# One slot of a windowed attention loop in another order on TensorE: scores first, product with V behind them, projection unit in two halves

## The edit

In a slot, TensorE now does: scores; the product with V of the slot two before (it was the slot before); transposes of heads 0 and 1 of the slot before; in four slots of a chunk the transposes of a block of x, now into `o_bank`, once the result there has been read; the first half of the projection unit; transposes of heads 2 and 3; the second half. The bank `o_bank` is thus shared by x and the product with V, with new waits on both. ScalarE and VectorE take their work in an order that goes with it: the unit is copied out at the start of the next slot, the normalisation lies between the maxima, one copy of transposes between the exponentials. The plan of which unit belongs to which slot is shifted. The work itself is the same, but for a drain that is one slot longer at the end.

```diff
-PLAN = {0: ["Q2"], 1: ["Q3"], 2: ["X0", "O"], 3: ["X1", "V0"], 4: ["X2", "V1"], 5: ["X3", "K0"], 6: ["O"],
-        7: ["K1"], 8: ["K2"], 9: ["K3"], 10: ["O"], 11: ["V2"], 12: ["V3"], 13: ["Q0"], 14: ["O"], 15: ["Q1"]}
+PLAN = {0: ["Q2"], 1: ["Q3"], 2: ["O"], 3: ["V0"], 4: ["V1"], 5: ["V2"], 6: ["O"], 7: ["K0"], 8: ["K1"],
+        9: ["K2"], 10: ["O"], 11: ["K3"], 12: ["V3"], 13: ["Q0"], 14: ["O"], 15: ["Q1"]}
+X_SLOT = 2
 ...
+                    if done and done[0] in "KQ":
+                        keep(*done, 1 - half)
                     if s % GROUPS == 1 and not (first and q == 0):
                         att_split(c * CB - 1 + q, (q + 1) % 2, previous_out(c, first, last, q))
-                    for t, kind, i, u, hi_no in us:
-                        if t == s and kind in "KQ":
-                            high(kind, i, u, hi_no, 1 - half)
+                    if has_previous:
+                        copy_even(n - 1, 1 - parity, 0, keys_before)
+                    exponential(n, parity, 0, keys)
+                    if x_in_slot(s, last) is not None:
+                        x_split(c, x_in_slot(s, last))
+                    exponential(n, parity, 1, keys)
+                    if has_previous:
+                        copy_even(n - 1, 1 - parity, 2, keys_before)
+                    exponential(n, parity, 2, keys)
+                    exponential(n, parity, 3, keys)
 ...
                     has_previous = not (first and s == 0)
-                    keys, keys_before = seen(phase, s), seen(phase, s - 1)
+                    done = unit_in(c, first, last, s - 1)
+                    if done and done[0] == "O":
+                        finish_out((s - 1) // GROUPS, half, c * CB - 1 + (s - 1) // GROUPS, done[2])
+                    elif done and done[0] in "VW":
+                        finish(*done, 1 - half)
                     if has_previous:
                         invert(n - 1, 1 - parity)
-                        copy_odd(n - 1, 1 - parity, 1, keys_before)
-                    for t, kind, i, u, hi_no in us:
-                        if t == s and kind == "X":
-                            finish(kind, i, u, hi_no, 1 - half, c + 1)
                     maximum(n, parity, 0, keys)
                     maximum(n, parity, 1, keys)
+                    if not (first and s < 2):
+                        normalise(n - 2, parity, (s - 2) % GROUPS, ((s - 2) // GROUPS) % 2)
+                    if has_previous:
+                        copy_odd(n - 1, 1 - parity, 1, keys_before)
+                    maximum(n, parity, 2, keys)
+                    maximum(n, parity, 3, keys)
+                    if x_in_slot(s, last) is not None:
+                        dve.wait_ge(x_high, c * CB + x_in_slot(s, last) + 1)
+                        x_rest(x_in_slot(s, last), o_bank, x_free)
                     if has_previous:
                         copy_odd(n - 1, 1 - parity, 3, keys_before)
-                    maximum(n, parity, 2, keys)
 ...
-            def product(dst, stat_hi, stat_lo, mov_hi, mov_lo):
-
-                for t in range(KT):
+            def product(dst, stat_hi, stat_lo, mov_hi, mov_lo, part):
+
+                for t in part:
                     nc.tensor.matmul(dst, stat_hi(t), mov_hi(t), start=(t == 0), stop=False)
                     nc.tensor.matmul(dst, stat_hi(t), mov_lo(t), start=False, stop=False)
                     last = nc.tensor.matmul(dst, stat_lo(t), mov_hi(t), start=False, stop=(t == KT - 1))
                 return last
 
 ...
+            def turn_x(i, bank):
+                for t in range(KT):
+                    last = nc.tensor.transpose(bank[:, t * P:(t + 1) * P], x_in[:, i, t * P:(t + 1) * P], ident[:, :])
+                return last
+
+            WHOLE, EARLY, LATE = range(KT), range(KT // 2), range(KT // 2, KT)
 ...
+            def begin(kind, i, u, c, q):
+
+                pe.wait_ge(unit_free, u)
+                if kind == "V":
+                    pe.wait_ge(x_free, c * CB + i + 1)
+                elif kind == "K":
+                    pe.wait_ge(x_free, c * CB + CB)
+                elif kind == "O":
+                    pe.wait_ge(att_low, c * CB + q)
+                elif kind == "W":
+                    pe.wait_ge(wf_loaded, 16)
+
             def step(c, half, first, last_step, phase):
-                us = units(c, first, last_step)
                 for s in range(SLOTS):
                     n, parity, q, g = c * SLOTS + s, s % 2, s // GROUPS, s % GROUPS
                     has_previous = not (first and s == 0)
-                    if s > 0:
-                        q1, g1, half1 = (s - 1) // GROUPS, (s - 1) % GROUPS, half
-                    else:
-                        q1, g1, half1 = CB - 1, GROUPS - 1, 1 - half
+                    q2, half2 = ((s - 2) // GROUPS, half) if s > 1 else (CB - 1, 1 - half)
                     keys, keys_before = seen(phase, s), seen(phase, s - 1)
+                    score(n, c, q, g, half, phase, keys)
+                    x_before = x_in_slot(s - 1, last_step)
+                    if x_before is not None:
+                        pe.wait_ge(x_free, c * CB + x_before + 1)
+                    if not (first and s < 2):
+                        attend(n - 2, parity, q2, (s - 2) % GROUPS, half2, seen(phase, s - 2))
                     if has_previous:
                         turn(n - 1, 1 - parity, 0, keys_before)
                         turn(n - 1, 1 - parity, 1, keys_before)
-                    for t, kind, i, u, _ in us:
-                        if t == s and kind == "X":
-                            unit(kind, i, u, None, c + 1)
-                    score(n, c, q, g, half, phase, keys)
+                    if x_in_slot(s, last_step) is not None:
+                        i = x_in_slot(s, last_step)
+                        pe.wait_ge(att_done, count(n - 1))
+                        pe.wait_ge(normed, (c + 1) * CB + i + 1)
+                        turn_x(i, o_bank).then_inc(x_turned, 1)
+                    mine = unit_in(c, first, last_step, s)
+                    if mine:
+                        begin(*mine, c, q)
+                        unit(mine[0], mine[1], EARLY)
                     if has_previous:
                         turn(n - 1, 1 - parity, 2, keys_before)
                         turn(n - 1, 1 - parity, 3, keys_before)
-                    for t, kind, i, u, _ in us:
-                        if t == s and kind != "X":
-                            unit(kind, i, u, c * CB - 1 + q, c + 1)
-                    if has_previous:
-                        attend(n - 1, 1 - parity, q1, g1, half1, keys_before)
+                    if mine:
+                        unit(mine[0], mine[1], LATE).then_inc(unit_done, 1)
 ...
             last_slot = BLOCKS * GROUPS - 1
+            attend(last_slot - 1, 0, CB - 1, GROUPS - 2, 1, END)
             for h in range(HG):
                 turn(last_slot, 1, h, END)
             attend(last_slot, 1, CB - 1, GROUPS - 1, 1, END)
-            unit("O", 0, UNIT0 + (CHUNKS - 1) * len(FULL) + len(step_units(False, True)), BLOCKS - 1, None)
+            begin("O", 0, UNIT0 + (CHUNKS - 1) * len(FULL) + len(step_units(False, True)), CHUNKS, 0)
+            unit("O", 0, WHOLE).then_inc(unit_done, 1)
```

More of the change, by code:

```diff
@@ L83 @@
 FULL = step_units(False, False)
-WITH_HI = "X"
-HI_FULL = sum(k in WITH_HI for _, k, _ in FULL)
 def preln_block_kernel(nc, x, wq, bq, wk, bk, wv, bv, wo, bo, wf, bf, out):
@@ L194, in preln_block_kernel @@
         unit_high = sem("unit_high")
+        x_turned = sem("x_turned")
+        x_high = sem("x_high")
+        x_free = sem("x_free")
         unit_free = sem("unit_free")
@@ L228, in preln_block_kernel, with unit_in, x_in_slot @@
         UNIT0 = len(HEAD_START) - 1
-        HI0 = sum(u[0] in WITH_HI for u in HEAD_START)
         def units(c, first, last):
-            lst, hi = [], 0
             base = UNIT0 + c * len(FULL) + (1 if first else 0)
[L235 to L238, removed]
+            return [(s, kind, i, base + j) for j, (s, kind, i) in enumerate(step_units(first, last))]
+        def unit_in(c, first, last, s):
+            if s < 0:
+                return None if first else ("Q", 1, UNIT0 + c * len(FULL) - 1)
+            return next(((kind, i, u) for t, kind, i, u in units(c, first, last) if t == s), None)
+        def x_in_slot(s, last):
+            return s - X_SLOT if not last and 0 <= s - X_SLOT < CB else None
         def out_unit(c, first, last, s):
-            return next(u for t, kind, _, u, _ in units(c, first, last) if t == s and kind == "O")
+            return next(u for t, kind, _, u in units(c, first, last) if t == s and kind == "O")
         def steps(eng, step):
@@ L339, in step @@
                 us = units(c, first, last)
-                for s, kind, i, u, _ in us:
-                    if kind == "X" and i == CB - 1:
-                        sp.wait_ge(unit_done, u + 1)
+                for s, kind, i, u in us:
```

(114 more changed lines are left out.)

## The program it belongs to

```python
x = x + attention(layernorm(x))      # q, k, v, o projections 512 x 512 with biases
x = x + ffn(layernorm(x))
# attention, per head (dh = 32):
scores = q @ k.T * dh ** -0.5 + where(|i - j| <= 128, 0, -inf)
out = softmax(scores) @ v
# ffn: q_input = clip(round(x / (max|x| / 127))), q_weight = ternary(weight); out = q_input @ q_weight.T * scales + bias
```

## Baseline

| what | value |
|---|---|
| median of 3 runs | 1743.62 us (1743.27 to 1747.84) |
| profiled execution, its own time | 1747.21 us |
| its span in the trace | 1745.4 us |
| TensorE (PE) busy | 1691.0 us, 97% |
| VectorE (DVE) busy | 1257.5 us, 72% |
| ScalarE (ACT) busy | 1113.6 us, 64% |
| GpSimd (POOL) busy | 274.8 us, 16% |
| granted TensorE clock, mean | 0.988 |

### One profiled run, no edit

One profiled execution on the slowest core, in us unless ns is written; L12 is line 12 of the kernel. 1 busy time (PEld: TensorE's weight loads), 2 busy tenths in 40 slices (PEclk: granted clock), 3 DMA queues, 4 the chain that ended last, 5 costly groups with the idle time before them and its releaser, 6 DMA issues.

```text
span 1745.4 us, 47127 instructions
## 1 busy us (share of the span) xinstructions
PE 1691.0 (97%) x15366; PEld 1224.3 (70%) x15377; DVE 1257.5 (72%) x3907; ACT 1113.6 (64%) x2955; POOL 274.8 (16%) x467
## 2 busy tenths in 40 slices
PE   7999999999999999999999999999999999997698
PEld 6677777777777777777777777777777777765454
DVE  5677777767777767777677776777677776677677
ACT  2566666666666656666666656666666666665497
POOL 1011111111111111111111111111211111111100
PEclk9999999999999999999999999999999999998799
DMA  4000101010100101010010101001010101012296
GB/s 169 25 26 26 50 14 50 26 50 14 50 26 26 50 16 50 26 38 26 26 50 22 42 27 45 19 26 50 26 44 19 50 26 38 26 50 74 93 373 252
DMA packets 48666, 93.09 MB, mean 53 GB/s; under 512 B 4512, under 2 KB 4512, under 8 KB 48416
## 3 DMA queue, kind: packets, MB, share of 16 engines
q1 hardware_dynamic: 48416, 89.93, 15.1%
HBM read 56.37 MB, written 33.55 MB: 52 GB/s over the span
## 4 chain that ended last, share of the span: by engine, by line
PE 93%; DVE 3%; issue 2%; ACT 1%; DMA 0%; POOL 0%; DVEq 0%; POOLq 0%; SPq 0%; ACTq 0%
PE bank L954 22%; PE bank L876 14%; PE bank L878 13%; PE bank L877 13%; PE bank L941 12%; PE bank L971 11%; PE bank L1025 3%; PE bank L958 2%; PE bank L887 2%; PE bank L1022 1%; PE bank L1015 1%; DVE probs L726 1%; DMA probs<-in_L_attn_wk_dram 0%; DVE xt_lo L621 0%; ACT probs L547 0%
## 5 line engine op out<-in xcount | busy, mean ns | idle before, releaser
L547 ACT ACTIVATE probs<-probs,neg_max 128x384 f32<-128x384 f32 (+1 forms) x1024 | 609.1, 597 | 70.7 <-DVE neg_max L726 66.9
L726 DVE CUSTOM_DVE_ANT_0 probs<-bank,mask 128x384 f32<-128x384 f32 (+1 forms) x1024 | 510.3, 535 | 82.7 <-PE bank L941 82.1
L533 ACT COPY probs_t<-bank 128x384 f32<-128x384 f32 (+1 forms) x512 | 238.2, 465 | 480.0 <-PE bank L954 479.4
L954 PE MATMUL bank<-ident,probs 128*128 128x128 f32 x2944 | 440.0, 284 | 11.6 <-issue 6.9
L954 PEld LDWEIGHTS bank<-ident,probs 128*128 128x128 f32 x2944 | 316.0, 142 | 189.4 <-issue 119.3
L712 DVE COPY probs_t<-bank 128x384 f32<-128x384 f32 (+2 forms) x512 | 311.3, 608 | 76.9 <-PE bank L954 66.1
L941 PE MATMUL bank<-keys_t,queries_t 32*128 32x384 f32 (+2 forms) x2304 | 233.6, 484 | 0.8 <-DVE v L630 0.8
L971 PE MATMUL bank<-probs_t,v 128*32 128x128 f32 x5888 | 216.0, 279 | 9.4 <-issue 5.3
L463 POOL COPY spread<-inv_sum 128x128 f32<-128x128 f32 x256 | 74.6, 291 | 922.2 <-DVE inv_sum L716 612.8
L971 PEld LDWEIGHTS bank<-probs_t,v 128*32 128x32 f32 x5888 | 146.9, 110 | 98.1 <-issue 92.1
L547 ACT ACTIVATION_READ_ACCUMULATOR probs<-probs,neg_max 128x1 f32 x1024 | 192.4, 188 | 0.0
(11 more groups left out here) (113 smaller groups left out, 2295.8 us busy)
## 6 DMA issues: line engine op xcount, KB each, us to landing
x_in<-in_L_attn_x_dram SPq DMA_DIRECT2D x16, 1024.0 KB, 5.5
x_res<-in_L_attn_x_dram SPq DMA_DIRECT2D x64, 256.0 KB, 2.7
out_dram<-x_res SPq DMA_DIRECT2D x64, 256.0 KB, 2.1
out_dram<-v SPq DMA_DIRECT2D x32, 512.0 KB, 6.1
x_early<-out_dram SPq DMA_DIRECT2D x24, 512.0 KB, 5.5
keys_t<-out_dram SPq DMA_DIRECT2D x8, 512.0 KB, 7.2
probs<-in_L_attn_wk_dram SPq DMA_DIRECT2D x1, 1024.0 KB, 7.8
probs_t<-in_L_attn_wv_dram SPq DMA_DIRECT2D x1, 1024.0 KB, 10.4
```

The costliest lines, as they stand in the source:

```text
L533: nc.scalar.copy(probs_t[:, parity, h * WIN + keys[0] * P:h * WIN + keys[1] * P], t_bank[0][:, keys[0] * P:keys[1] * P]).then_inc(out_even, 1)
L547: nc.scalar.activation(probs[:, j, cols], probs[:, j, cols], ACT.Exp, bias=neg_max[:, j:j + 1], scale=-1.0, accum_out=row_sum[:, j:j + 1]) ...
L726: nc.vector.tensor_tensor_reduce(out=probs[:, j, cols], in0=scores[h][:, cols], in1=mask[:, cols], scale=-SCALE, scalar=FAR, op0=ALU.add, ...
L954: last = nc.tensor.transpose(t_bank[h % 2][:, j * P:(j + 1) * P], probs[:, parity * HG + h, j * P:(j + 1) * P], ident[:, :])
```

## Forecast, written ahead of the run

The prediction took TensorE's own stream to bound the loop. From 1743.6 us it took off 38 for the saved tile switches and added 6 for x transposes waiting on normalisation, giving 1712 us, between 1685 and 1760.

## Timing with the edit

Run time went down by 1.5%.

The change made the kernel faster: 1717.3 us (median of 4, 1716.25 to 1720.61) against 1743.97 us (1743.27 to 1747.84), a ratio of 0.9846 with a 95% interval of 0.9826 to 0.9866: a gain of 1.5%, clear of the noise and below 2%. The forecast was 1712 us with a range of 1685 to 1760.

What follows compares the result with a forecast made beforehand.

Steps and rivals of the forecast that it cites:

- The main cause: In each TensorE slot, tile size changes three times instead of four, saving one switch of about 0.15 us.
- The size per slot: One tile switch less saves about 0.15 us in each of 256 slots, 38 us in all.
- That unit and transposes change over nearly free: Inside the projection unit, transposes and second half keep the full tile, so both were expected to start nearly free.
- The cost of the shared bank: In 64 slots, x transposes wait for VectorE's normalisation: 0.1 us each allowed, 6 us in all.
- the premise that what VectorE waits for costs nothing: In the loop, TensorE hardly idles, so waits of VectorE or ScalarE cost nothing; only TensorE's own stream counts.
- The rival by copies: Raised after the result, at the second transposes pair: its 0.80 us before came from waiting for a copy; no chance given.

## Review

### Why the prediction was right, and where its terms were off

**The main cause held: one change of tile size less in each slot.** In the order before, TensorE went four times a slot between full tiles and tiles of 32 rows or 32 columns; in the new order three times, because scores and product with V stand together and the second pair of transposes stands inside the unit, on full tiles like it. That pair fell from 0.80 to 0.66 us, and a plain slot from 6.12 to 6.00, which at 0.128 us in each of the 255 distances between slots makes about 32.6 us. With the product with V put between two full-size transposes of the changed kernel, so that there were four changes again, the plain slot was 6.15 us and the kernel took 1757.2 us instead of 1717.3, though the recorded waits for copies stayed small (4.3 us in 600). The Trainium skill ("TensorEngine Tiling (Array Packing)", section "Key Properties") says that a change of tiling mode drains TensorE. The traces agree that such a change costs time, and give the price here: 0.13 to 0.16 us a change in a plain slot. Whether a drain is what costs it they don't show.

**The size per slot was nearly right.** The prediction took the saving as 0.15 us in each of 256 slots, 38 us, from the difference between a pair's 0.80 us and six single transposes of 0.11. The 161 plain slots gained 0.128 us each, some 5 us less over all slots than the 38; cutting the unit in two gives a little back (its two halves take about 1.39 us each, 2.78 in all, against 2.75 in one piece).

**That unit and transposes change over nearly free held too.** The prediction read this from the trace of before (the unit behind the small transpose started at full pace) and expected it the other way. It does: 0.66 us for the pair behind half a unit.

**The cost of the shared bank was mis-sized.** The prediction allowed 6 us for the transposes of x, which must wait until VectorE has read the product with V from the bank: 0.1 us a slot by guess, in 64 slots (60 have them). The wait is 0.2 us in a full slot, and more where the window has two blocks of keys, so that TensorE arrives earlier while VectorE still takes its maxima first. In the trace the 60 slots with x rose from 386.0 to 392.5 us, where the tile change alone should have taken 7.7 off: 14.2 us for the sharing. With these transposes 1.4 us later in the slot, behind the first half of the unit, they took 374.9 us, 17.6 less, and the kernel 1698.6 us. So the sharing cost two to three times the allowance, and lost all that these slots gained by the tile change.

**Gains that the prediction had left out made up for it, and that is luck.** In the trace the return of the loop cost 7.2 us less, the last chunk 4.9 us less, and one slot in nearly every chunk that had been 6.25 to 6.55 us long fell to about 6.0 or less (5.3 us less for 15 slots); without the share of the tile change these are about 13 us that stood in no term, against some 5 us too much for the tile change and 8 too little for the sharing. So the time came within 5.3 us of the forecast 1712 although its terms were further off. Part of the 13 us may belong to the profiled execution of before, which had a mean clock of 0.988 and lay 3.2 us above its median: of seven other executions six with a mean clock of 0.989 took 1746.1 to 1747.9 us, and one with 0.992 took 1743.6. The 15 long slots also correct the premise that what VectorE waits for costs nothing: there TensorE had waited for VectorE, 0.22 us in the slot looked at. Why the last chunk gained is not settled; no run isolated it.

**The rival by copies was wrong.** Before the change, weight loads of the transposes were recorded waiting 59 times in 96 slots for ScalarE's copies, and after it 6 times; so the gain could have been more room for copies. With the halves of the unit alone, in the old order, the second pair had that room and was as short as after the change, but the divided slot took 6.20 us, not 6.00, and the kernel 1793.3 us, since the saving at the second pair is paid back where the half starts behind the scores on small tiles. The first matmul behind the scores took 0.43 us instead of 0.23. (Most of the rise to 1793.3 us is another matter: the half came before its bank was free, and other work waited for later copies.) Room for the copies matters in another way: with the unit in one piece behind both pairs, TensorE stood waiting for the copy of the first pair, a plain slot mostly took 6.58 us and the kernel 1861.6. The halves don't save the time; they keep the pairs apart with work on full tiles, so that the saved tile change isn't lost to a wait.

### What to carry to other kernels

Where TensorE is full, read its time from starts, not from its busy share, and list the changes of tile size in a period; each cost about 0.13 to 0.16 us here, so work on small tiles belongs together, and what has to lie between two dependent pieces should have the tile size of its neighbours. When a bank is shared to free another, find what the reader of the bank does first in its own order: with two maxima ahead of the read, the wait for it cost 17.6 us here, and a later place for the writer removed it. A unit of work moved earlier in a slot also needs its bank earlier, and other work then finds its copies later: with the unit cut in two in the order of before, the kernel took 47 us more, although a cut slot that waited for nothing grew by less than 0.1 us.

### What the runs showed of the hardware that was not expected

The return of the loop stops TensorE, for a time that differed with the order of the work there. The timeline of TensorE before the change, the first slots after the return:

```profile
1042.00 0.87 PE L954 MATMUL bank<-ident,probs 128*128 128x128 f32 x6 [3.37 <-issue]
...
1044.02 1.54 PE L954 MATMUL bank<-ident,probs 128*128 128x128 f32 x6
1045.36 0.42 PE L958 MATMUL bank<-ident,spread 128*128 128x128 f32 x1
...
```

The same after the change:

```profile
1023.03 1.25 PE L964 MATMUL bank<-keys_t,queries_t 32*128 32x128 f32 x16 [1.81 <-issue]
```

In windows of these stretches (busy time of each engine, then the granted clock as a share of full speed), before and after:

```profile
1042.00:1046.00 4.00, 4.00 (x30) 3.09 (x31) 1.97 (x7) 1.52 (x5) 1.52 (x2) 0.66 0.03 6
```

```profile
1023.00:1026.00 3.00, 2.97 (x48) 2.41 (x49) 0.79 (x4) 0.67 (x2) 0.55 (x2) 1.00 0.06 14
```

Before, TensorE idled 3.37 us at the return, and behind it the granted clock was 0.66 of full speed over 4 us, a mix of the levels of 2.4 and 1.2 GHz: a pair of transposes took 1.34 us to the small one behind it instead of 0.71 (start to start). From 1049 to 1055 us it was 1.00. After the change TensorE idled 1.81 us at the return, and the clock stayed at full speed in the window behind it. The two returns in the trace cost 11.2 us over plain slots before and 4.6 after.

The order is not all of it. With the transposes of x moved behind the first half of the unit, the order at the return is that of the changed kernel, and the idle time alike, but the clock fell there:

```profile
1010.44 1.25 PE L964 MATMUL bank<-keys_t,queries_t 32*128 32x128 f32 x16 [1.69 <-issue]
```

```profile
1010.40:1014.40 4.00, 3.96 (x47) 3.19 (x47) 1.43 (x6) 0.68 (x2) 1.21 (x2) 0.66 0.04 10
```

In that run the two returns cost 6.1 us, and with the order of before and the unit in halves 7.8, each with a fall of the clock behind one of the two; in the trace of before it fell behind both, in that of after behind none. So part of the 7.2 us between before and after may go with the execution that was profiled. Why the idle time is shorter in the new order no run isolated.
